# More unread products ahead of two token turns and behind the bias products, and weight pieces split in another order of chunks

## The edit

The spare products ahead of the first half of the turn become 12 in group 3 and 11 in group 7, from 4 in each; those behind the expert biases in group 7 become 7, from 4. The pieces of `prep_rest` change chunks: `U` in chunks 3 and 4 (before: 9 and 10), `W1` in 5 to 8 (4 to 7), `Q`, `K`, `V` in 9, 10 and 11 (before: `Q` and `K` in 8, `V` in 11), and the scalings of `t12` and `u2` in 12 and 13 (both in 11). The number of pieces and the work of each stay.

```diff
@@ -82,6 +82,7 @@
 TOKEN_TURNS = 10
 HB = 6
 SPARE = 4
+FIRST_SPARE = {3: 12, 7: 11}
@@ -1275,18 +1276,17 @@
             def prep_rest(c):
                 if c == 1:
                     scales(2, len(SEGS))
-                elif 4 <= c < 8:
-                    parts("W1", c - 4, 4)
                 elif c == 2:
                     parts("R")
-                elif c == 8:
-                    for name in ("Q", "K"):
-                        parts(name)
-                elif c in (9, 10):
-                    parts("U", c - 9, 2)
-                elif c == 11:
-                    parts("V")
+                elif c in (3, 4):
+                    parts("U", c - 3, 2)
+                elif 5 <= c < 9:
+                    parts("W1", c - 5, 4)
+                elif c in (9, 10, 11):
+                    parts("QKV"[c - 9])
+                elif c == 12:
                     link(v.tensor_scalar(t12[:, 0, :], t12[:, 0, :], scale_of(winv, "U"), None, ALU.mult))
+                elif c == 13:
                     link(v.tensor_scalar(u2[:, :, :], u2[:, :, :], scale_of(wscale, "U"), None, ALU.mult))
                     assert step[0] == SPLIT_READY
@@ -1864,7 +1864,7 @@
                 if g + 3 < GROUPS:
                     tok_rows(g + 3)
                 for n in turns_at(g - GROUPS)[0:1]:
-                    turn16_half(n, 0, bank[4], SPARE)
+                    turn16_half(n, 0, bank[4], FIRST_SPARE.get(g, SPARE))
                     turn32_half(n, 0, bank[5])
                 tok_out(g)
                 for n in turns_at(g - GROUPS)[0:1]:
@@ -1875,7 +1875,7 @@
                         prep_small()
                     elif g == 7:
                         prep_expert_biases()
-                        keep_running(bank[6], SPARE)
+                        keep_running(bank[6], SPARE + 3)
                     elif g in (3, 4):
                         pe.wait_ge(prep_dve, EPS_ADDED)
                         keep_running(bank[6], SPARE + 1)
```

## The computation

```python
h = tok(x, W, b)                                # 128 images 96x96: Haar maps, resize, @ W + b -> [128, 64, 64]
h = h + attn0(layernorm(h), Wq, Wk, Wv, Wo)     # 8 heads: relu(sum_h sigmoid(8 q k^T) v @ Wo)
h = h + moe0(layernorm(h), gamma, beta, Wr, br, W1, b1, W2, b2)   # top 2 of 8 experts, gelu
h = h + attn1(layernorm(h), Wq, bq, Wk, bk, Wv, bv, Wl, bl, gamma, beta)  # softmax, batch norm, relu
h = h + dense1(layernorm(h), Wr, br, W1, b1, ..., W2, b2, ..., Wo, bo)    # 8 experts, all weighted
```

## The kernel as it stood

| what | value |
|---|---|
| time, median of 3 runs | 587.1 us (586.48 to 587.69) |
| the profiled execution's own time | 587.17 us |
| its span in the trace | 585.4 us |
| mean granted TensorE clock | 0.974 |
| PE busy | 532.6 us (91%) |
| DVE busy | 377.3 us (64%) |
| ACT busy | 371.7 us (63%) |
| POOL busy | 284.1 us (49%) |

### Profiler output for the unedited kernel

The page is one execution under the profiler, slowest core; times in us unless marked ns, Lnnn a source line. Parts: engine busy times, 40 slices in busy tenths (PEclk is TensorE's granted clock), DMA queues, the critical chain, the costliest instruction groups (busy, mean ns, idle before and its releaser), DMA issues.

```text
span 585.4 us, 14845 instructions
## 1 busy us (share of the span) xinstructions
PE 532.6 (91%) x5528; PEld 297.7 (51%) x5528; DVE 377.3 (64%) x1128; ACT 371.7 (63%) x730; POOL 284.1 (49%) x491
## 2 busy tenths in 40 slices
PE   3979889899999998979989999979999988999996
PEld 1735556677777675333434344457856643333332
DVE  2465846546667774368787677788858725656564
ACT  2056737868887788977657677547847863454551
POOL 9455540426655565476676767762218846000000
PEclk9997968999999999999999999979999998999999
DMA  9953230000000040143242433100000000101001
GB/s 181 198 144 86 73 91 1 2 3 3 3 2 4 1 149 5 33 136 100 87 142 91 141 118 126 55 1 2 4 2 1 3 1 0 28 18 28 19 23 32
DMA packets 45719, 31.32 MB, mean 53 GB/s; under 512 B 34160, under 2 KB 35920, under 8 KB 45648
## 3 DMA queue, kind: packets, MB, share of 16 engines
q1 hardware_dynamic: 44592, 29.68, 19.3%
q0 software_dynamic: 1056, 0.68, 0.7%
HBM read 25.90 MB, written 4.46 MB: 52 GB/s over the span
## 4 chain that ended last, share of the span: by engine, by line
PE 58%; POOL 16%; DVE 11%; issue 6%; ACT 5%; DMA 1%; SPq 1%; POOLq 0%; DVEq 0%; ACTq 0%
PE bank L1689 53%; POOL rstd L673 6%; POOL late L783 4%; POOL xcat L749 3%; ACT arena L987 2%; DVE late L1482 2%; DVE xn L1330 2%; PE bank L2249 1%; ACT xn L892 1%; DVE hmean L1324 1%; PE bank L1847 1%; DMA x32all<-in_L_attn_Wo_dram 1%; PE bank L1819 1%; POOL h L788 1%; ACT x16all L856 1%
## 5 line engine op out<-in xcount | busy, mean ns | idle before, releaser
L1689 PE MATMUL bank<-x16all,whi 128*128 128x512 f16 (+1 forms) x320 | 108.2, 370 | 4.7 <-ACT arena L987 2.5
L1689 PE MATMUL bank<-x16all,wlo 128*128 128x512 f16 (+1 forms) x320 | 107.3, 366 | 0.0
L987 ACT ACTIVATE arena<-bank,b1c,wscale 128x512 f32<-128x512 f32 x128 | 90.5, 781 | 10.3 <-PE bank L1689 10.2
L783 POOL TENSOR_TENSOR late<-late 128x512 f32<-128x512 f32 x48 | 60.9, 1269 | 45.1 <-DVE late L1482 44.9
L749 POOL TENSOR_TENSOR xcat<-xn,xcat 128x256 f16<-128x256 f32 x64 | 43.1, 679 | 75.7 <-ACT xcat L856 74.9
L856 ACT ACTIVATE x16all<-bank 128x512 f16<-128x512 f16 (+1 forms) x64 | 38.4, 600 | 49.2 <-PE bank L1819 31.9
L1689 PE MATMUL bank<-arena,w 128*64 128x512 f32 x256 | 63.3, 606 | 4.8 <-DVE late L1482 4.7
L673 POOL TENSOR_TENSOR rstd<-rstd,minus_half 128x4 f32<-128x4 f32 (+1 forms) x62 | 64.2, 1036 | 4.9
L1362 DVE COPY arena<-bank 128x512 f32<-128x512 f32 x80 | 52.4, 687 | 19.5 <-PE bank L1689 19.1
L1689 PEld LDWEIGHTS bank<-x16all,whi 128*128 128x128 f16 (+1 forms) x320 | 28.8, 101 | 65.4 <-ACT arena L987 23.7
L1482 DVE SCALAR_TENSOR_TENSOR late<-bank,cols,stage 128x512 f32<-128x512 f32 x64 | 46.1, 737 | 24.3 <-issue 14.0
(11 more groups left out here) (246 smaller groups left out, 1007.1 us busy)
## 6 DMA issues: line engine op xcount, KB each, us to landing
stage<-expert_weights SPq DMA_DIRECT2D x128, 128.0 KB, 2.9
stage<-in_x_dram SPq DMA_DIRECT2D x8, 576.0 KB, 7.1
tokens<-late SPq DMA_DIRECT2D x8, 256.0 KB, 2.2
h<-tokens SPq DMA_DIRECT2D x8, 256.0 KB, 3.1
out_dram<-h SPq DMA_DIRECT2D x16, 128.0 KB, 2.0
arena<-in_L_ffn_W_dram SPq DMA_DIRECT2D x2, 256.0 KB, 3.7
x32all<-in_L_attn_Wo_dram SPq DMA_DIRECT2D x2, 128.0 KB, 6.1
w<-in_L_ffn_W_dram POOLq DMA_DIRECT2D x1, 256.0 KB, 8.6
```

The costliest lines, as they stand in the source:

```text
L783: nc.gpsimd.tensor_tensor(y[:, 0, :], y[:, 0, :], y[:, k, :], ALU.add).then_inc(tree_step, 1)
L987: nc.scalar.activation(gbuf[:, ck.u, e, :], bank_of(ck, "up", f"e{e}")[:, :], ACT.Gelu, bias=b1c[:, e:e + 1], scale=scale_of(wscale, "W1") ...
L1689: return mm(out, lhsT, rhs, start=start, stop=stop)
```

## Measured

New time over old: 0.9873, so faster.

| | before | after |
|---|---|---|
| time, median of 3 runs | 587.1 us | 581.15 us (580.22 to 581.93) |
| ratio, 95% interval | | 0.9873 (0.9833 to 0.9914) |
| the profiled execution's own time | 587.17 us | 581.93 us |
| its span | 585.4 us | 580.1 us |
| mean granted clock | 0.974 | 0.982 |

The kernel became 5.95 us faster; 7.4 us were forecast, and the time lies in the range. Windows of the changed kernel (stretch, its length, busy us of PE, PEld, DVE, ACT and POOL, granted clock, DMA share, GB/s). The first three are those of the earlier trace rows; in the kernel before, the stretches of 220 to 250 and 465 to 480 us all had 1.00.

A forecast was written before the change was run, and what follows sets the result against it. TensorE was taken to bound the kernel where the change acts, twice at its lower clock. Returns of 2.8 and 3.7 us from two clock falls plus 0.9 us from late pieces gave 7.4 us, so 579.7 us, range 577.0 to 585.0.

The forecast's parts named there:

- The free products: Ahead of the turns of groups 3 and 7: eight and seven more products fill waiting time and delay nothing.
- The two returns: Token turns of groups 3 and 7: first clock fall returns 2.8 of 3.3 us, second 3.7 of 6.3 us.
- its limit by VectorE: First chunk: TensorE waits for 2.38 us of magnitudes on VectorE, which do not shrink; the second fall returns 3.7 us.
- The late pieces: Chunk 10 and those beside it: shorter VectorE pieces save about 1.2 us; scalings moved to chunks 12 and 13 return 0.3.
- the sum: Whole kernel: 2.8 us from the first fall, 3.7 from the second, 0.9 from the late pieces, 7.4 us in all.
- The way to the other side: Longer spare runs of groups 3 and 7: clock still low, products take twice 0.22 us, kernel ends near 590 us.

## Review

### Why the prediction was right, and what it left out

**The main cause.** The kernel became faster because TensorE lost less time at 1.2 GHz. A stretch at this lower level is called a fall of the clock here; its lost clock is (1 - granted clock) x length. In the profiled execution of the kernel before, the clock fell to 1.2 GHz at 43.3 us, within a wait of 2.47 us for GpSimd ahead of a token turn, and at 77.5 us, 1.7 us behind the end of such a wait of 1.75 us; the mean granted clock was 0.83 from 45 to 60 us and 0.58 from 75 to 90 us. With unread products in those waits they shrank to 0.77 and 0.25 us, and the clock was 1.00 in both stretches. Eight traces were taken: one of the kernel before, two of the changed kernel, and one each of five variants. They agree: where the first wait was open (2.47 to 2.49 us) the clock fell in three of three, where it was filled (0.71 to 0.77 us) in none of five; where the second was open (1.75 and 1.76 us) it fell within 2 us in three of four and 5.9 us behind in the fourth, where it was filled (0.25 and 0.26 us, or no wait left) in none of four. Over 5 executions of the changed kernel and 15 of the kernel before, on the same chip, the lost clock, (1 - clock) x span, went from 16.9 to 9.3 us on average and the time from 588.5 to 582.3 us. At the 0.61 us of time that a us of lost clock costs over these executions, that is 4.6 of the 6.2 us. The rest is not accounted for one by one; the new order of the weight pieces alone gave 0.8 +- 0.7 us at equal clock, that is after the same price per us of lost clock was taken off both kernels. That it is the filled wait, and not the mere number of products, was shown with the seven products added ahead of group 7's turn moved behind the bias products: the same products, the 1.75 us wait open again, 13.0 us of lost clock, and 5.0 +- 3.5 us more time, with four of five executions faster where the wait was filled than all eleven where it was not.

The Trainium skill, "TensorE: Matmul & The Clock Gate", Part 1, says that the clock has two levels and that the level is set by how busy TensorE has been recently. The two levels agree with the products' durations here: 0.62 us and 1.03 us for the same eight products.

**The free products, right.** The prediction held that eight products added ahead of group 3's turn and seven ahead of group 7's end before the rows are split and delay nothing. The twelve that now stand in group 3 end at 43.46 us, before the turn at 44.23, and the eleven in group 7 at 73.12, before 73.37. At equal clock the kernel with group 3's products alone is 0.3 +- 0.7 us faster than the kernel before, so no cost can be seen. The three products behind the biases were to cost 0.65 us; at equal clock the kernel with group 7's alone is 0.9 +- 0.8 us slower, which agrees.

**The two returns, right in kind and a little small in the pair of traces.** 2.8 us were forecast for the first fall and 3.7 us for the second with its limit by VectorE, which takes the magnitudes of weights for the first chunk. The traces show 3.0 us and 4.4 us. The limit was real: TensorE's turn of the maxima waits 0.78 us for the 2.38 us of magnitudes, where it did not wait before. But the prediction took off about 2 us for it without a working, and it counted 6.3 us of lost clock in a fall that went on to 91.2 us and had 6.8 us; the two partly cancel. And these are sizes of one pair of executions. With group 3's products alone the mean gain was 1.9 +- 1.7 us and with group 7's alone 2.7 +- 1.6 us, less than the pair of traces shows. One reason is seen: the same open waits of group 3 and group 7 had falls of half the size and less in other traces (1.65 for 3.3 us, and 3.45 for 6.3 us).

**The late pieces, right.** For the new order of the weight pieces 1.2 us of gain were forecast and 0.3 us given back. In the traces TensorE's turns gain 1.2 us up to chunk 12 and give back 0.4 us in chunk 13, where one scaling now stands behind a step of the router. With the new order alone the plain mean shows nothing (+0.2 +- 1.4 us); at equal clock it is 0.8 +- 0.7 us faster.

**What failed: the sum was carried to the end unchanged.** It said 2.8 + 3.7 + 0.9 = 7.4 us, as if the clock behind 100 us stayed as the trace before had it. In the traces the difference reaches 7.7 us at 219 us, more than forecast, and ends at 5.3 us. Three short falls stood in this execution of the changed kernel, at 226, 246 and 468 us, each with about 1.7 us of lost clock, and none of them in that of the kernel before. The waits ahead of the first two are as long in both (1.56 us, and 2.24 against 2.25). Nor is it the changed kernel that brings them: in its other profiled execution it had none of the three. With five more products in attention chunk 6, so that all behind came 1.1 us later, two of the three were gone, and the time was 581.09 us; whether the shift did that or chance is open. Behind the wait of 2.24 us six of all eight traces fall, with old and new order of the weight pieces; the kernel before's profiled execution is one of the two that do not. So that trace had luck behind 220 us, and the sum that was carried through it counted on the same luck. A wait of 1.48 us at 59 us shows the chance most plainly: a long fall behind it in one execution of the changed kernel, which took 587.18 us, and none with group 3's products alone, nor in the kernel with five more products in chunk 6, whose token stage is the same as the changed kernel's. The prediction took each fall as fixed to its wait; the traces show it as a chance that each open wait runs.

The same Part 1 of the Trainium skill's page says that the hardware's watching runs free of the kernel and that the point of the change therefore varies from run to run of one kernel. The traces agree: the unedited changed kernel had three short falls behind 220 us in one execution and none of them in another.

**The way to the other side, not met where it was feared.** The prediction's worst case was that the clock is already low when the longer runs of spare products begin, so that they cost double. In both profiled executions of the changed kernel the twelve took 2.76 us and the eleven 2.55 us, about 0.22 us for each further one, as at full speed. The slowest of its eight executions, 587.18 us, did lose some 6 us, near the time of the kernel before, but to a fall from 60.4 to 77.5 us that had ended when the eleven began at 78.55 us. The double price was seen with the seven products moved behind the biases: there fourteen ran at 1.2 GHz and took 5.98 us.

**What stays open.** How long a fall becomes, and why the second came at half its size and 4 us later when only group 3 was changed, was not settled; the runs show that it varies, not by what. The 95% interval of the gain over the 5 and 15 executions (6.2 +- 3.5 us) also covers the 7.4 us of the forecast, so how much the kernel loses again behind 220 us on average is not known; 2.4 us is what one pair of traces shows.

### What to carry to other kernels

Unread products that fill a wait of TensorE are free as long as they end before the wait does, and they must stand in the wait: the same seven products put behind the wait and the next work made the kernel 5.0 +- 3.5 us slower on average. Read a wait ahead of dense work as a fall of the clock that may or may not come. Count its cost by how often it comes, over several executions with their mean clock and over the traces of all variants, not by the one trace: here the one trace of the kernel before had a clean stretch where six of eight traces fall. And compare versions at equal clock where the executions spread: a gain of 0.8 us that the plain times hid behind +- 1.4 us could just be seen at +- 0.7 us.

### What the runs showed of the hardware

- Executions of the unchanged kernel ran from 583.12 to 592.44 us with mean granted clocks from 0.982 to 0.960. The clock goes with most of it: 0.61 to 0.66 us of time for each us of lost clock, with 0.91 as the correlation in 25 executions.
- The table has waits of the eight traces, and in how many of the traces with that wait the clock fell within it or at most 2 us behind it:

| wait of TensorE, us | for what | fell |
|---|---|---|
| 3.91 to 3.92 | GpSimd, at 383 to 390 us | 8 of 8 |
| 2.47 to 2.49 | GpSimd, group 3's turn, open | 3 of 3 |
| 2.20 | VectorE, at 479 to 486 us | 7 of 8 |
| 2.24 to 2.25 | GpSimd, at 245 to 252 us | 6 of 8 |
| 1.75 to 1.76 | GpSimd, group 7's turn, open | 3 of 4 |
| 1.56 to 1.57 | ScalarE, at 224 to 232 us | 1 of 8 |
| 1.40 to 1.48 | GpSimd, the turn at 58 to 61 us | 1 of 4 |
| 1.14 to 1.15 | GpSimd, the same turn | 0 of 4 |
| 0.71 to 0.77 | GpSimd, group 3's turn, filled | 0 of 5 |
| 0.66 to 0.72, two of them 1.7 us apart | GpSimd, at 466 to 474 us | 3 of 8 |

- So on the whole a longer wait was followed by a fall more often, but no length decides it: 1.48 and 2.25 us stand on both sides, and short waits close together were followed by one too.
- The same spot lost different amounts in different executions: behind group 7's open wait 6.3 us of lost clock in the kernel before (0.58 over 15 us) and 3.45 us with group 3's products alone (0.77); behind group 3's open wait 2.55 us (0.83) and 1.65 us (0.89) within 45 to 60 us.
